# Unbroken blocks in device memory for the loads and stores of a two-layer graph network

**Profiler page.** How to read it: one execution, slowest core, us unless ns; L and a number is a source line. 1 busy time by engine, 2 the same in 40 slices (tenths; PEclk the granted TensorE clock), 3 DMA queues, 4 the chain that set the end, 5 groups by cost and what they waited for, 6 DMA issues and landing times.

```text
span 64.2 us, 1110 instructions; the slowest of 8 cores (61.3 to 64.2 us)
## 1 busy us (share of the span) xinstructions
PE 53.8 (84%) x388; PEld 49.0 (76%) x388; DVE 44.2 (69%) x122; ACT 33.4 (52%) x70; POOL 27.2 (42%) x33
## 2 busy tenths in 40 slices
PE   2946619199999999999999999999599999999700
PEld 0305215099999999999999999999399999899600
DVE  1033163056979995399799599899999999748710
ACT  5200038203678469549186878949069988441000
POOL 4004035307937448970995894398404000070000
PEclk9999999999999999999999999999999999999999
DMA  0697898994000000000000000000000000004980
GB/s 0 131 188 129 236 229 255 360 352 146 18 0 0 0 0 0 10 0 0 5 0 0 0 0 15 0 0 0 0 0 0 0 0 10 0 0 157 230 257 10
DMA packets 3029, 4.40 MB, mean 68 GB/s; under 512 B 464, under 2 KB 1360, under 8 KB 3024
## 3 DMA queue, kind: packets, MB, share of 16 engines
q1 hardware_dynamic: 3024, 4.33, 24.0%
HBM read 3.28 MB, written 1.05 MB: 67 GB/s over the span
## 4 chain that ended last, share of the span: by engine, by line
PE 64%; DMA 15%; DVE 9%; SPq 3%; ACT 1%; issue 1%
PE psum L522 46%; DMA aT<-in_adjT 15%; PE psum L553 8%; PE psum L591 6%; DVE node_lo L448 5%; PE psum L619 2%; SPq L218 1%; ACT feat L330 1%; SPq L212 1%; PE psum L663 1%; DVE x_pair L442 1%; DVE stats L396 1%; DVE node_lo L436 1%; DVE x_pair L486 1%; SPq L221 1%
## 5 line engine op out<-in xcount | busy, mean ns | idle before, releaser
L304 ACT ACTIVATE h<-x_pair,shift,rstd 128x256 f32<-128x256 f32 x16 | 8.8, 598 | 9.7 <-DVE shift L411 9.7
L396 DVE BATCH_NORM_STATS2 stats<-x_pair 128x6 f32<-128x256 f32 x16 | 6.0, 416 | 8.7 <-DMA x_pair<-in_x 8.6
L270 POOL TENSOR_TENSOR rstd<-ve,minus_half 128x2 f32<-128x2 f32 x8 | 5.9, 736 | 14.2 <-DVE ve L406 14.1
L522 PE MATMUL psum<-w_hi,feat_hi 128*128 128x256 f32 x32 | 8.3, 293 | 0.0
L522 PE MATMUL psum<-w_lo,feat_hi 128*128 128x256 f32 x32 | 8.0, 283 | 0.0
L286 POOL TENSOR_TENSOR feat_lo<-feat,feat_hi 128x512 fp32r<-128x512 f32 x4 | 5.2, 1293 | 4.8 <-DVE feat_hi L432 4.8
L553 PEld LDWEIGHTS psum<-aT,h 128*128 128x128 f32 x32 | 5.3, 256 | 2.3 <-DMA aT<-in_adjT 2.3
L553 PE MATMUL psum<-aT,h 128*128 128x128 f32 x32 | 5.6, 342 | 1.6 <-DMA aT<-in_adjT 1.6
L542 PE MATMUL psum<-qk 128*128 128x256 f32 x8 | 4.1, 674 | 3.4 <-DMA qk<-in_qkT 3.4
L542 PEld LDWEIGHTS psum<-qk 128*128 128x128 f32 x8 | 2.3, 323 | 5.3 <-DMA qk<-in_qkT 5.0
L522 PEld LDWEIGHTS psum<-w_hi,feat_hi 128*128 128x128 f32 x32 | 6.1, 190 | 0.1
(11 more groups left out here) (75 smaller groups left out, 149.5 us busy)
## 6 DMA issues: line engine op xcount, KB each, us to landing
x_pair<-in_x SPq DMA_DIRECT2D x4, 256.0 KB, 7.6
w_raw<-in_w SPq DMA_DIRECT2D x3, 256.0 KB, 8.2
out<-x_pair SPq DMA_DIRECT2D x3, 256.0 KB, 3.2
qk<-in_qkT SPq DMA_DIRECT2D x2, 256.0 KB, 5.7
aT<-in_adjT SPq DMA_DIRECT2D x4, 128.0 KB, 8.4
wv_raw<-in_wv SPq DMA_DIRECT2D x1, 256.0 KB, 8.6
out<-x_pair SPq DMA_DIRECT2D x2, 128.0 KB, 2.7
b_all<-in_b SPq DMA_DIRECT2D x1, 128.0 KB, 8.8
```

Of the source, the lines that this page charges most:

```text
L270: pool.tensor_tensor(rstd[p][:], ve[p][:], minus_half[:], ALU.pow).then_inc(rstd_made[layer], 1)
L304: nc.scalar.activation(dst[p][:, g], x_pair[p][:, g], ACT.Relu, bias=shift[p][:, g:g + 1], scale=rstd[p][:, g:g + 1]).then_inc(made, 1)
L396: last = nc.vector.bn_stats(stats[p][:, g, :], x_pair[p][:, g, :])
L522: last = nc.tensor.matmul(o, left_lo if w == "left" else left_hi, right_lo if w == "right" else right_hi, start=first and n == 1, stop=fin ...
```

**Starting point.**

| | before |
|---|---|
| median of 3 runs | 66.52 us (66.08 to 66.74) |
| span of the profiled execution, slowest core | 64.2 us |
| the same execution's spans over the 8 cores | 61.3 to 64.2 us |
| PE busy | 53.8 us (84%) |
| DVE, ACT, POOL busy | 44.2, 33.4, 27.2 us |
| packets of the DMA engines | 3029, 4.40 MB |
| chain that ended last | PE 64%, DMA 15%, DVE 9% |

**Computes.**

```python
h = jnp.maximum(_layernorm(x), 0.0)                  # x: (64, 128, 256), adj: (64, 128, 128)
g = relu(adj @ (h @ W1) + b1)
g = relu(adj @ (g @ W2) + b2)
x = x + (adj @ (g @ W3) + b3)
h = jnp.maximum(_layernorm(x), 0.0)
q, k = split(h @ Wqk); v = h @ Wv                    # Wqk: (256, 512)
w = mask * einsum('bid,bid->bi', q, adj @ (k * mask)) / sqrt(256)
x = x + softmax(w, axis=1)[:, :, None] * v
```

**Change tried.** Each transfer's part of memory becomes one unbroken block. x, the adjacency and the result are laid out with the pair outermost: (pair, node, graph of the pair, feature). The q and k weights are laid out with the half outermost. The host prepares the arrays and brings the result back to its shape. On the chip, only the addresses on the memory side differ. The other weights were unbroken already.

```diff
--- before.py
+++ after.py
@@ -81,10 +81,10 @@
 
 
 def gnn_kernel(nc, x, adjT, cols, qkT, weights, b3, out):
-    N, B, F = x.shape
+    PAIRS, N, _, F = x.shape
     assert N == P and F == 2 * P
     C = F // P
-    PAIRS = B // GB
+    B = PAIRS * GB
     SCALE = float(F) ** -0.5
 
     with ExitStack() as ctx:
@@ -209,13 +209,13 @@
         @block.sync
         def _(sp):
             def load_x(p):
-                sp.dma_start(x_pair[p][:], x[:, p * GB:(p + 1) * GB]).then_inc(x_loaded[p], 16)
+                sp.dma_start(x_pair[p][:], x[p]).then_inc(x_loaded[p], 16)
 
             def load_adj(p):
-                sp.dma_start(aT[p][:], adjT[:, p * GB:(p + 1) * GB]).then_inc(adj_loaded[p], 16)
+                sp.dma_start(aT[p][:], adjT[p]).then_inc(adj_loaded[p], 16)
 
             def load_qk(d):
-                sp.dma_start(qk[:, d], qkT[:, d]).then_inc(qk_loaded[d], 16)
+                sp.dma_start(qk[:, d], qkT[d]).then_inc(qk_loaded[d], 16)
 
             def load_weight(name):
                 sp.dma_start(raw[name][:], weights[name]).then_inc(weight_loaded[name], 16)
@@ -236,13 +236,13 @@
                     sp.wait_ge(early_out_made, p + 1)
                 else:
                     sp.wait_ge(out_made, GB * (p - EARLY_PAIRS + 1))
-                sp.dma_start(out[:, p * GB:(p + 1) * GB], x_pair[p][:]).then_inc(out_stored, 16)
+                sp.dma_start(out[p], x_pair[p][:]).then_inc(out_stored, 16)
 
             for p in STORE_ORDER:
                 store_pair(p)
             for n in range(B - GB, B):
                 sp.wait_ge(out_made, n - GB * EARLY_PAIRS + 1)
-                sp.dma_start(out[:, n], x_pair[PAIRS - 1][:, n % GB]).then_inc(out_stored, 16)
+                sp.dma_start(out[PAIRS - 1][:, n % GB], x_pair[PAIRS - 1][:, n % GB]).then_inc(out_stored, 16)
             sp.wait_ge(out_stored, 16 * (PAIRS - 1 + GB))
 
         @block.gpsimd
@@ -681,15 +681,19 @@
         w = np.asarray(w)
         return np.ascontiguousarray(w.reshape(-1, P, w.shape[1]).transpose(1, 0, 2))
 
+    def by_pair(rows):
+        graphs, n, f = rows.shape
+        return np.ascontiguousarray(rows.reshape(graphs // GB, GB, n, f).transpose(0, 2, 1, 3))
+
     qkT = np.asarray(L1_gnn_Wqk).T
-    shared = {"in_qkT": np.ascontiguousarray(qkT.reshape(2, -1, P, qkT.shape[1]).transpose(2, 1, 0, 3)),
+    shared = {"in_qkT": np.ascontiguousarray(qkT.reshape(2, -1, P, qkT.shape[1]).transpose(1, 2, 0, 3)),
               "in_w1": by_chunk(L0_gnn_W1), "in_w2": by_chunk(L0_gnn_W2), "in_w3": by_chunk(L0_gnn_W3), "in_wv": by_chunk(L1_gnn_Wv),
               "in_b3": np.ascontiguousarray(L0_gnn_b3)}
     bias_cols = [np.asarray(b).reshape(-1, P).T for b in (L0_gnn_b1, L0_gnn_b2)]
     per_core = []
     for graphs, adjs, masks in zip(*(np.split(np.asarray(a), CORES) for a in (x, adj, nodemask))):
-        per_core.append({"in_x": np.ascontiguousarray(graphs.transpose(1, 0, 2)),
-                         "in_adjT": np.ascontiguousarray(adjs.transpose(2, 0, 1)),
+        per_core.append({"in_x": by_pair(graphs),
+                         "in_adjT": by_pair(adjs.transpose(0, 2, 1)),
                          "in_cols": np.ascontiguousarray(np.concatenate([masks.T] + bias_cols, axis=1)), **shared})
 
     nc = bacc.Bacc("TRN2", target_bir_lowering=False, num_devices=1)
@@ -698,4 +702,4 @@
     gnn_kernel(nc, dram["in_x"], dram["in_adjT"], dram["in_cols"], dram["in_qkT"], {k: dram[f"in_{k}"] for k in WEIGHTS},
                dram["in_b3"], result)
     r = run_bass_kernel_spmd(nc, per_core, core_ids=list(range(CORES)))
-    return np.concatenate([core["out_0"].transpose(1, 0, 2) for core in r.results])
+    return np.concatenate([core["out_0"].transpose(0, 2, 1, 3).reshape(-1, *x.shape[1:]) for core in r.results])
```

**Effect.** Change in run time: -4.4%.

The kernel after took 63.4 us (median of 4 runs, 62.81 to 63.7) beside 66.63 us (66.08 to 67.42) for the kernel before. The ratio is 0.956, with a 95% interval of 0.950 to 0.962: it is 4.4% faster, by some 3 us. In some executions, whatever the kernel, cores show a lower granted clock or longer spans than in the others; the ratios here leave such executions out, the medians do not.

The account below looks back on a forecast made before the run. The prediction took the wait for the first loads, then TensorE work, to bound the kernel. 66.52 us less 0.2 us for loads and about nothing for stores gave 66.3 us, range 65.0 to 67.1 us.

Parts of the forecast that it names:

- What bounds the kernel: Start: chain waits 9.92 us on the first adjacency pair's load; from 12.99 us almost all TensorE work, so earlier loads move the run.
- What the change leaves alone: All transfers: only gaps between blocks in memory go; row sizes per partition, instructions, bytes, queue order and issue time stay.
- The load term: First loads: unbroken blocks take 0.2 us, an estimated 2%, from the 9.92 us wait for the first adjacency pair.
- The store term: Stores at the end: about nothing gained, their 3.2 us to landing being mostly the way of a transfer almost alone.
- The way to the other side: Early loads: 4 and 8 KB strides collide across eight cores; first adjacency 2 us sooner, 64.5 us; faster by over 1%: 0.35.

**Why the prediction was wrong.**

The main cause of the outcome: before, the rows of x and of the result lay 8 KB apart in memory and those of the adjacency and of the q and k weights 4 KB apart, and with these pitches the DMA packets took longer. In the profiled runs the eight cores moved 182 GB/s in the mean between 2 and 10 us before, and 247 GB/s after; a packet of 2 KB took 157 and 124 ns there, and a store packet of 2 KB 89 to 145 ns in the mean of a core before, and 84 ns after. The kernel before with every block as broken as it was, but at a pitch of 9 and 5 KB instead of 8 and 4, took 64.2 us, beside 64.32 us for the kernel after and 66.9 us for the kernel before on the same chip. So the gain of 3 us is not that of unbroken blocks; they are one way of leaving that pitch.

Point by point:

- **What bounds the kernel: right in the main.** The prediction said that the first loads hold up TensorE, and that from about 13 us on it is almost all TensorE work, so that what lands sooner moves the whole run. In core 5, the second q and k half landed 2.8 us sooner, its product began 2.8 us sooner, and the last arithmetic started 2.2 us sooner. The other 1.0 us of the 3.2 us by which the span fell lies behind it, in the wait for the stores.
- **What the change leaves alone: right.** Packets, bytes and size classes are the same on both pages (3029 packets, 4.40 MB). The prediction also said that no issue time moves; it did: SyncE issued its last load at 9.4 to 11.5 us before and at 8.4 to 9.2 us after.
- **The load term: the step that failed.** The prediction took 0.2 us, 2% of the 9.92 us wait for the first adjacency. With the stores put back and the loads as after, the mean span was still 1.4 us under before (62.08 against 63.46 us), seven times the term. The 2% was no reading of a row. It came with comparing the W loads (unbroken, 8.2 us to landing) with the x loads (broken, 7.6 us) and finding no advantage. But time from issue to landing on one shared queue tells little of a transfer's own layout: in the mean of the eight cores' medians it went from 6.9 to 7.2 us for the adjacency, whose blocks became unbroken, and from 6.9 to 7.1 us for W, which was not touched. The row that pointed to the answer was in the prediction, 122 GB/s at a busy share of 0.81 against 363 at 1.02: engines that were busy at a third of the bytes. That was noted as a candidate and priced at almost nothing. One core's 2 us could not have priced it either, since core 6 of the kernel after has 82 GB/s at 0.52 in the same 2 us; the mean of 2 to 10 us over the eight cores could, 182 against 247 GB/s.
- **The store term: the second step that failed.** It was set to about nothing, since the 3.2 us to landing were taken for the way of a transfer that is almost alone. With only the stores in unbroken blocks the mean span fell by 0.8 us (62.93 against 63.76 us), and the last wait was 1.3 to 1.5 us, where before had 1.8 to 2.9. The median landing of a whole store fell from 3.1 to 2.1 us in the mean of the eight cores of the two profiles. All of it lies behind the last arithmetic, so it counts in full. Whether a store's packets waited for those of its own core or of the other cores, which store at about the same time, no run separates.
- **The way to the other side: the nearest.** The prediction's strongest rival, strides of 4 and 8 KB that fall on the same parts of memory, had the first adjacency 2 us sooner and the time at 64.5 us. The first adjacency did land 2.1 us sooner in the mean of the eight cores (11.4 to 9.3 us); by mean spans the loads were worth 1.4 us of it, and the rival lacked the 0.8 us of the stores. The measured 63.4 us lay under the range, which ended at 65.0 us and so left out this rival's own 64.5 us. A mechanism that a row pointed to had deserved a place inside the range.

The Trainium skill, in "Perfetto Trace Analysis", section "Contiguity and DMAs", says that for transfers contiguity matters only within an SBUF partition line. By that rule this change, which left every partition's line as it was, would bring nothing. The measurement decides: it brought 4.4%. The rule holds in one narrower sense, since the kernel before with rows at a pitch of 9 KB had broken blocks and the full gain in time.

The Trainium skill, in "DMA: Bandwidth & Descriptors", section "Latency and other measured facts", tells of row pitches at large powers of two that lower the rate, from 2 MiB on (512 KiB keeps 207 GB/s, 4 MiB has 103), of a 4 KiB padding that restores it, and gives its channel explanation as an inference. The cure agrees with the runs here: 1 KB or 2 KB of padding per row brought 228 and 245 GB/s, where the kernel after had 236 to 247 and the kernel before 182. The size does not carry over: here 4 and 8 KB already cost, with small transfers on eight cores at once.

What stays open: why a pitch of 8 KB costs on nearly every core and one of 16 KB only on some (164 to 252 GB/s within one run), and which parts of memory the packets wait for. No run here looks inside the memory. That the longer packets come from the layout in memory is shown; that they wait for each other, and that it is a matter of channels or banks, is only argued. Padding also moves where arrays can begin, and no run holds that apart from the pitch. The share of the q and k halves alone is open as well (0 to 0.9 us), and the adjacency was never put back alone.

**What to carry to other kernels.**

When the DMA engines are busy and packets of one size take longer than in another stretch or run (here 157 against 124 ns for 2 KB), look at the pitch of the rows in memory, and try a layout with one block per transfer or with 1 KB of padding per row; both gave the same time here (64.32 and 64.2 us). Compare rates over a long window and all cores, not times from issue to landing on a shared queue, and never one core's page with another core's. Count a kernel's last stores in full: nothing hides them, and the slowest core pays for their scatter.

**What the runs showed of the hardware that was not expected.**

- The cost of a pitch is uneven over the cores, in each case in one profiled execution. With only x at 8 KB, the four odd cores ran at 151 to 167 GB/s and the four even ones at 238 to 251. With only the result at 8 KB, the median store landed after 2.5 to 2.6 us on cores 0, 1, 4 and 5 and after 3.1 to 3.4 us on cores 2, 3, 6 and 7.
- In the profiled execution after, TensorE's clock fell early in four cores. In core 6, TensorE waited 2.4 us for the second q and k half, up to 7.95 us, and the granted clock was 0.56 between 8 and 10 us and 0.58 between 10 and 12 us, that is in part at 1.2 GHz instead of 2.4. In the profiled execution before, all eight cores kept 1.00 between 2 and 10 us. That the change does this is not shown: over all executions and cores the granted clock is 0.98 in the mean for the kernel before, on either chip, and for the kernel after 0.98 in the result and 0.97 on the second chip. What the fall cost no run measured.
- The loads that nobody touched moved too, the early ones most: in the mean of the eight cores W1 landed at 10.4 us before and at 8.9 us after, W3 at 16.3 and 16.0 us. The last load of a core landed at 16.4 us instead of 16.7: the gain lies in the first loads, and hardly in the end of loading.
